# GpSimd's weighings ahead of its parts and mixes, ScalarE's roundings behind the next pair's first gelu

**Profile.** The page is one execution under the profiler, slowest core; times in us unless marked ns, Lnnn a source line. Parts: engine busy times, 40 slices in busy tenths (PEclk is TensorE's granted clock), DMA queues, the critical chain, the costliest instruction groups (busy, mean ns, idle before and its releaser), DMA issues.

```text
span 1764.5 us, 38688 instructions
## 1 busy us (share of the span) xinstructions
PE 1643.8 (93%) x14784; PEld 1409.3 (80%) x14784; DVE 1162.3 (66%) x2810; ACT 896.8 (51%) x2027; POOL 685.6 (39%) x747
## 2 busy tenths in 40 slices
PE   0799999999999999999999999999999999999986
PEld 0787878879788887878879787887878888787855
DVE  7768486674857668485775848568484765847563
ACT  3226445464545636455463644636454463645564
POOL 4354253443434434253443435344343443425131
PEclk9899999999999999999999999999999999999988
DMA  7222332334232233322333232233422333313222
GB/s 134 39 43 71 72 74 60 67 84 84 59 79 63 73 68 80 76 67 64 70 76 79 69 74 69 61 69 80 89 59 63 75 76 69 78 42 73 67 71 72
DMA packets 219790, 125.22 MB, mean 71 GB/s; under 512 B 118744, under 2 KB 217432, under 8 KB 217432
## 3 DMA queue, kind: packets, MB, share of 16 engines
q1 hardware_dynamic: 219608, 122.76, 31.9%
HBM read 23.59 MB, written 18.87 MB: 24 GB/s over the span
## 4 chain that ended last, share of the span: by engine, by line
PE 61%; DVE 18%; ACT 5%; SPq 5%; issue 4%; DMA 4%; POOL 3%; DVEq 0%; ACTq 0%; POOLq 0%
PE conv_ps L929 26%; PE dw_ps L1001 10%; PE two_ps L970 8%; PE inv_ps L952 7%; PE inv_ps L983 6%; SPq L383 4%; DMA zside<-z 3%; PE two_ps L942 3%; DVE patches L806 3%; DVE st L614 2%; DVE z L786 2%; ACT z L522 2%; POOL yg L453 2%; DVE st L764 1%; DVE mix L717 1%
## 5 line engine op out<-in xcount | busy, mean ns | idle before, releaser
L929 PE MATMUL conv_ps<-x_hi,taps_hi 128*128 128x288 f32 x1728 | 541.8, 314 | 21.9 <-DVE taps_lo L873 14.9
L929 PE MATMUL conv_ps<-x_hi,taps_lo 128*128 128x288 f32 x1728 | 538.8, 312 | 0.0
L929 PE MATMUL conv_ps<-x_lo,taps_hi 128*128 128x288 f32 x1728 | 530.4, 307 | 0.0
L453 POOL TENSOR_TENSOR yg<-yg,fft_col 80x576 f32<-80x576 f32 x256 | 292.0, 1143 | 370.6 <-ACT yg L536 370.6
L929 PEld LDWEIGHTS conv_ps<-x_hi,taps_hi 128*128 128x128 f32 x1728 | 328.6, 190 | 57.3 <-issue 38.5
L786 DVE COPY z<-inv_ps 64x288 f32<-64x288 f32 (+2 forms) x768 | 331.9, 432 | 50.6 <-PE inv_ps L983 32.6
L929 PEld LDWEIGHTS conv_ps<-x_hi,taps_lo 128*128 128x128 f32 x1728 | 328.5, 190 | 27.5 <-issue 21.7
L446 POOL TENSOR_TENSOR x_lo<-xt,x_hi 128x288 fp32r<-128x288 f32 x192 | 156.3, 818 | 491.6 <-ACT x_hi L506 491.6
L522 ACT ACTIVATE z<-inv_ps 64x288 f32<-64x288 f32 (+2 forms) x768 | 302.3, 394 | 80.3 <-PE inv_ps L983 63.1
L929 PEld LDWEIGHTS conv_ps<-x_lo,taps_hi 128*128 128x128 f32 x1728 | 328.8, 190 | 14.9 <-issue 12.7
L774 DVE TENSOR_TENSOR yg<-two_ps,fft_col 80x288 f32<-80x288 f32 x512 | 209.4, 449 | 101.1 <-PE two_ps L970 99.6
(11 more groups left out here) (112 smaller groups left out, 1719.8 us busy)
## 6 DMA issues: line engine op xcount, KB each, us to landing
zside<-z SPq DMA_DIRECT2D x768, 78.0 KB, 2.8
x<-in_x_dram SPq DMA_DIRECT2D x64, 288.0 KB, 6.1
xb<-x SPq DMA_DIRECT2D x256, 72.0 KB, 2.1
out_dram<-xb SPq DMA_DIRECT2D x64, 288.0 KB, 4.5
dw<-in_dw_taps_dram SPq DMA_DIRECT2D x4, 1024.0 KB, 15.1
wout<-in_w_out_dram SPq DMA_DIRECT2D x8, 4.0 KB, 2.0
zside<-in_c_grid_dram SPq DMA_DIRECT2D x1, 121.5 KB, 2.1
xb<-in_l_weight_dram SPq DMA_DIRECT2D x4, 12.0 KB, 1.7
```

The source lines that it names most:

```text
L453: pool.tensor_tensor(spectrum[0:NFR, m % YRING], spectrum[0:NFR, m % YRING], fft2_col[0:NFR, GC * m:GC * (m + 1)].unsqueeze(2).broadcast_t ...
L929: done = mm(conv_ps[a % CONV_BANKS][:, 0:CN], taps[:, j, dx, :], data[:, j, :, dx:dx + W], start=(i == 0), stop=(i == MACS - 1))
```

**Old kernel.**

- median of 3 runs: 1770.94 us (1768.92 to 1773.03)
- the profiled execution: 1766.54 us, span 1764.5 us
- PE busy: 1643.8 us (93%)
- DVE, ACT, POOL busy: 1162.3 (66%), 896.8 (51%), 685.6 (39%) us
- weighing, L453 POOL: x256, 1143 ns each; before it 370.6 us idle, for ACT's gelu
- rounding to x_hi, L506 ACT: x192, 443 ns each; before it 325.8 us idle, most for POOL's xt
- x_lo, L446 POOL: x192, 818 ns each
- gelu of the spectrum, L536 ACT: x256, 681 ns each
- inverse, L983 PE: 28.7 us idle before it, 28.6 for POOL's yg

**Reference program.**

```python
x = x + conv9x9(groupnorm(x), gaussian_kernels) + bias          # L0
h = conv1x1(groupnorm(x), w_in) + b_in                          # L1, 64 channels
f = rfft2(h in 8x8 patches) * fft1
y = gelu(concat(f.real, f.imag))
h = irfft2(complex(y) * fft2)                                   # per patch
h = gelu(depthwise7x7(h) + b_dw)
x = x + conv1x1(h, w_out) + b_out
```

**Change tried.** In each step GpSimd now does the weighings first, then the parts (`transform`, `split_low`), then the mixes (`mix_inner`). On ScalarE the roundings of an odd step between 25 and 37 are held until the next pair of steps has done its first gelu. Passes without spectral layer or without convolution keep their order on ScalarE.

```diff
@@ GpSimd, one_pass
-                    for i, s in new_chunks(MIX, it, n, conv, prep):
-                        mix_inner(i, s)
+                    for step in (taken(n, conv) if spectral else ()):
+                        weigh(last, step - DFT_STEP)
                     for i, a in ahead(it, n, conv, prep):
                         transform(i, a)
                         split_low(i, a)
+                    for i, s in new_chunks(MIX, it, n, conv, prep):
+                        mix_inner(i, s)
                     for r in (win_trips(n) if spectral else ()):
...
-                    for step in (taken(n, conv) if spectral else ()):
-                        weigh(last, step - DFT_STEP)
@@ ScalarE
+            def roundings(it, n, conv, prep):
+                for i, a in ahead(it, n, conv, prep):
+                    split_high(i, a, i == 0 and a < PARTS)
@@ ScalarE, one_pass
-                    for i, a in ahead(it, n, conv, prep):
-                        split_high(i, a, isinstance(i, int) and i == 0 and a < PARTS)
+                    held = spectral and conv and DW_STEP < n < STEPS - 1
+                    if not held:
+                        roundings(it, n, conv, prep)
                     if len(steps) == 2:
                         gelu_spectrum(last, n - DFT_STEP)
+                        if n > DW_STEP:
+                            roundings(it, n - 1, conv, prep)
                         for step in steps:
                             odd_to_z(last, step - IDFT_STEP)
                             gelu_pixels(last, step - DW_STEP)
```

**After the run.** Change in run time: -1.5%.

| | before | after |
|---|---|---|
| median of 4 runs | 1769.93 us (1766.49 to 1773.03) | 1742.58 us (1741.81 to 1743.86) |
| ratio | 1 | 0.9847, 95% interval 0.9826 to 0.9867 |
| span of the profiled execution | 1764.5 us | 1739.9 us |

The change made the kernel 27.35 us faster by the medians and 24.6 us by the two traces; the profiled execution of before was among its quickest (1766.54 us), which is most of the difference between these two numbers.

The account below looks back on a forecast made before the run. The prediction took TensorE to bound the kernel where the change acts, with only its own waits to win. Its terms, 15 x 0.4 + 14 x 0.95 = 19 us saved, gave 1752 us, range 1743 to 1762.

Parts of the forecast that it names:

- The aim: TensorE's inverse transform waiting for GpSimd's weighing: 28.6 us in 31 waits, about two a pass, in two places.
- The first place: Step pair opening the depthwise stage: with GpSimd weighing before x_lo, 0.4 of TensorE's 0.86 us wait is kept, 15 times.
- The second place: Later in the pass, ScalarE's rounding moved behind the first gelu: 0.95 of TensorE's 1.06 us wait won, 14 times.
- The ceiling: Most that removing TensorE's waits for the weighings could give: 15 x 0.86 + 14 x 1.06 = 27.7 us.
- The way to end slower: Delayed roundings and mixes push a pair's first weighing behind its inverse, DMA wait takes first gain: 1778 us, slower chance 0.05.

**Why the prediction was right in direction and too small in size.**

**What made the kernel faster.** The main cause is GpSimd's mixes moving behind its part at step 31. With that alone the kernel took 1745.64 us against 1769.69 us, 24 of the 27 us; without the start and the last pass the traces show 20.7 of 24.2 us. Before, ScalarE's rounding of a part (x_hi) waited 3.52 us for GpSimd's xt, which two mixes delayed by 1.5 us; the gelu, the halo copies and the weighing of the spectral layer's last group (15, counted from 0) slid behind it, and TensorE's inverse of group 15 started 2.75 us behind that of group 14. Without the delay it starts 1.53 us behind, in each of 14 passes.

**The aim.** The prediction said that TensorE bounds the kernel, and that the only waits to win are its 28.6 us for the weighings, at two places of a pass. That was right: the waits are gone at both places, and the 1.1 us that are left lie in the last pass. But the DMA wait of the depthwise product of group 14, 10.1 us in all, could be won in part too and was not in the sum.

**The first place.** This is inverse 5, which waited for its weighing behind a part's x_lo. The prediction said that of 0.86 us a pass 0.4 would be kept, because SyncE issues the halo DMAs behind the relays of x1 (eight DMAs that copy x1 into xb), and they would not come sooner. The mechanism was right and the share too high: the inverse came 1.04 us sooner, and the depthwise product of group 2 gave back 0.87 us. The term held 6 us; 3.2 were kept by the spacings, and with the weighings first alone the kernel gained 3.0 us. Issuing the relays three steps later took that wait away in every pass, which shows that they cause it.

**The second place: the step that failed.** This is inverse 15, and its term was too small. The prediction took 0.95 of an idle time of 1.06 us, 14 x 0.95 = 13.3 us. The spacing of the two inverses fell by 1.22 us, 17.0 us in all. And behind it the way to the next pass shrank by 0.36 us in the mean, 5.0 us in all, which the sum did not have: ScalarE's halo copies of group 15 ended 4.36 us behind inverse 15 before and 4.01 us behind it after, so the halo DMAs could start sooner, and in the passes without a longer DMA wait the depthwise product of group 14, which waits for them, started 9.90 us behind inverse 15 in place of 10.25. In the other passes it still waited 0.4 to 1.2 us for its DMAs. Together that is 22.0 us in place of 13.3, 8.7 more.

**The sum, corrected.** 19.3 + 8.7 at the second place - 2.8 at the first - 1.0 on the way into the last pass = 24.2 us, what the traces show from the first inverse to the last pass. The two terms were off in opposite directions, so the sum missed by 5 us where its larger term missed by 8.7: that is luck. The medians (27.4 us) stand 3.1 us further apart than that, as the profiled execution of before was among its quickest.

**The ceiling.** The prediction called 15 x 0.86 + 14 x 1.06 = 27.7 us the ceiling. It was none: by the spacings the two places together were worth 15 x 1.04 + 14 x 1.22 = 32.7 us. The idle time in the row of an inverse's first matmul is less than what the wait costs, by 0.16 to 0.18 us each time.

**Which part of the change.** The prediction gave the second place to ScalarE's hold of the rounding, and saw the mixes only as a load on the next weighing. That was the wrong cause. With the hold alone the first gelu came sooner, but the second one, its weighing and the inverse did not follow as forecast, because the held rounding, which still waited 0.93 us for xt, now stood between them: 8.3 us, with 0.70 us of the 1.22 left. The mixes alone gave all of the 1.22. With everything but the hold the kernel took 1745.82 us beside 1742.97 with it, a difference that the intervals don't settle; the spacings show 1.5 us of it, on the way from inverse 15 to the next pass.

**The way to end slower.** The prediction feared a new wait for the weighing of a pair's first group. It did not come: at the tightest place, where the mixes stand in front of it, it ended 1.04 us ahead of its inverse. Of the second groups 11 and 15 were the tightest, with 0.40 us, so there is little room left. The other half of that rival, the DMA wait taking the first gain, did come, and took 13.0 of 15.5 us.

**What to carry to other kernels.**

When several engines work in program order, look for the instruction that others wait for and ask what stands ahead of it in its own queue that nobody needs yet; here two mixes of 0.8 us each, needed steps later, cost 21 to 24 us over 14 passes. Before counting a removed wait as gain, look up what the waiting engine needs next and from which queue: here SyncE's eight relays, 5.1 us of issuing, stood in front of it, and 13.0 of 15.5 us were lost again. Price a wait of TensorE by the spacing of the matmuls around it against a pass or pair that doesn't wait, not by the idle time in the row.

**What the runs showed of the hardware.**

**A wait costs TensorE more than its row says.** Inverse 5 carries 0.86 us of idle time and inverse 15 about 1.05 us in the kernel before; once the waits were gone, the same matmuls started 1.04 and 1.22 us sooner after the inverse in front. The weight loads in front of them showed 1.13 and 1.33 us of idle time, so the cost lies between the two rows. At the depthwise product of group 2 the gap was 0.22 us: in one pass of the changed kernel its row says 0.75 us and the spacing of the inverses around it 0.97. The Trainium skill, Perfetto Trace Analysis, section "Tensor Engine Instruction (MATMUL, LD_WEIGHTS)", says that a matmul's end in the profile is estimated from its size and not observed; an end put too late would shorten the idle time behind it, and this trace agrees in direction.

**SyncE's queue is a place in line.** The halo DMAs of groups 2 and 3 had their copies ready early: in one pass of the changed kernel the copies of group 3 ended at 765.80 us, SyncE was issuing the eight relays from 763.44 to 768.58, and the halo issues began at 768.68. So DMAs that were ready stood behind 5.14 us of issuing of others. Moving the relays three steps later moved the wait from group 2 to group 6.

**TensorE's clock in the last pass.** The last spectral pass has no convolution beside it, and there the granted clock falls. Windows of the kernel before (us, busy us of PE, PEld, DVE, ACT and POOL with counts, granted clock, DMA share, GB/s):

```profile
1690.00:1695.00 5.00, 3.16 (x22) 1.34 (x20) 2.84 (x7) 1.75 (x3) 2.28 (x2) 0.88 0.00 0
1695.00:1700.00 5.00, 5.00 (x28) 2.23 (x24) 4.47 (x12) 3.96 (x10) 2.12 (x2) 0.50 0.05 13
...
1705.00:1710.00 5.00, 5.00 (x48) 3.15 (x46) 2.61 (x7) 3.23 (x9) 1.14 (x1) 0.75 0.35 83
```

And of the changed kernel with SyncE's relays issued three steps later:

```profile
1670.00:1675.00 5.00, 5.00 (x36) 3.73 (x36) 2.48 (x7) 2.76 (x8) 1.63 (x2) 0.50 0.41 98
1675.00:1680.00 5.00, 5.00 (x37) 3.72 (x36) 2.77 (x7) 2.93 (x8) 1.15 (x1) 0.50 0.32 80
...
1690.00:1695.00 5.00, 4.00 (x32) 2.76 (x34) 1.63 (x5) 2.37 (x7) 2.17 (x2) 0.68 0.38 92
1695.00:1700.00 5.00, 5.00 (x38) 3.74 (x36) 2.83 (x7) 3.10 (x9) 1.15 (x1) 0.50 0.25 64
```

0.50 is the lower level, 1.2 GHz. It follows a stretch in which TensorE was busy 3.16 of 5 us. Inverses 6 and 7 of this pass start 4.26 us apart where it is granted (the kernel with the relays later), and 2.28 us apart at the full clock (the kernel before). In the kernel before the low stretch ended by 1710; with the relays later it lasted until after 1680 and came a second time at 1690. The last pass took 38.6 us in the one and 47.6 in the other, and 38.8 and 41.0 in two executions of the same changed kernel. All four executions with the relays later had a mean granted clock of 0.986 or 0.987, the eight of the changed kernel 0.988 or 0.989. So the tail alone moves the time by several us, as much as two of the experiments were about, and the spacings of the steady passes are the better measure there. The Trainium skill, TensorE: Matmul & The Clock Gate, "Part 1: The HAM clock gate", says that the gate follows how busy the array has been of late, with 1.2 GHz as its idle and 2.4 GHz as its busy state. The fall agrees; the rows don't show why the clock stayed at 0.50 while TensorE was busy for 5.00 of 5 us, as from 1670 to 1680. Why the kernel with the later relays met the longer stretch was not tried.
